# Layer 0 of a four-layer image kernel: windows cut from 8 x 8 blocks, q over 128 partitions, paced reload

## The chip, the cores and the metric

The kernel runs on the 8 cores of one Trainium2 chip. The batch has 8 images and each core computes one; the cores exchange nothing. The metric is the device time in microseconds (us) of the slowest core. Each core has TensorE (PE, matmuls into the eight banks of the accumulator memory PSUM), VectorE (DVE), ScalarE (ACT), GpSimd (POOL) and a queue of its own for DMA issues (SP), each with its own instruction stream, ordered against each other by semaphores. All data are float32.

## The reference

Four layers, each `x = x + layer(group_norm(x))`, over an image of 32 channels by 128 x 128. Only layer 0 is touched by the change:

```python
q = conv2d(conv2d(x, q_w, 0), q_dw, 1, groups=c)
kv = conv2d(conv2d(x, kv_w, 0), kv_dw, 3, groups=2 * c)
k, v = (kv[:, :c], kv[:, c:])
qp = patchify(q, PATCH)
kp = patchify(k, PATCH)
of = jnp.fft.fft2(qp) * jnp.fft.fft2(kp)
out = jnp.fft.ifft2(of).real.astype(x.dtype)
out = unpatchify(out)
mu = out.mean(axis=1, keepdims=True)
var = ((out - mu) ** 2).mean(axis=1, keepdims=True)
out = (out - mu) / jnp.sqrt(var + 1e-05) * ln_w[None, :, None, None] + ln_b[None, :, None, None]
out = out * v
out = conv2d(out, proj_w, 0) + proj_b[None, :, None, None]
```

That is: a 1x1 convolution and a depthwise one (3x3 for q, 7x7 for k and v), a product of the spectra of 8x8 patches of q and k, a norm over the channels, a multiplication by v, a projection. Layers 1 to 3 are groups of 3x3 convolutions with element-wise work between them.

## The kernel before

**Layout.** The 128 partitions hold four bands of 32 image rows, with 32 channels in each. Layer 0 works in two halves (`half` 0 is the upper 16 rows of each band, 1 the lower), each half in two groups of 16 channels (`cc`). So there are four parts (half, cc). A half has 64 patches of 8x8 in each of two patch rows.

**Windows.** The normalized image is cut into strips with overlap (`kvs`, `qs`): for each patch column 14 columns for kv, 10 for q. A window job is four matmuls that each take a 14-column piece of 8 or 6 rows as stationary operand (112 or 84 columns of it) and the 1x1 weights as moving operand (128 columns). So pixels come to lie on partitions and patches and channels in the free dimension. A job fills one bank; ACT copies it to `kvt` (line 824; for q to `qt`). There are 12 kv jobs for each part of half 0, 8 for each part of half 1, and 8 q jobs for each half: 56 jobs, 224 matmuls.

**Tables.** `make_tq` and `make_tk` (lines 445 and 459) build the tables `tq` and `tk`, which hold depthwise convolution and Fourier transform in one; `tv` comes ready from memory.

**Steps.** `patch_conv` runs 16 steps, four for each part. In a step PE makes the spectrum of k and, beside it in the other 64 columns of the array, the pixels of v (line 523), 4 channels by 128 patches in parts (0, 0), (0, 1), (1, 0) and 8 channels by 64 patches in (1, 1). It then makes the spectrum of q, with half of the channels on each half of the partitions (line 534). ACT copies k to `spec` in three pieces (line 837: 64, 32 and 32 partitions, since real and imaginary parts swap for the second half) and v to `vpix` in two (line 842). DVE multiplies `spec` by q in four pieces of 64 partitions (line 1088). POOL applies the norm's weights to v (`affine`, lines 1431 and 1432). The steps alternate between two pairs of banks, 4/5 and 6/7, so step n waits for the copies and the product of step n - 2.

**Norm and projection.** For each half, `inverse` (line 541) transforms back in four blocks, DVE centres (1098, 1100), ACT squares (854), DVE sums (1104), ACT takes the root (858), DVE inverts and scales (1110, 1113), POOL multiplies by v (`gate`, 1439), DVE or POOL adds (1116, 1444). PE transposes each block (572), ACT copies it (865), PE projects it (592). The x of half 1 is added on PE (`add_x`, 584). What PE does in each stage is written out by hand, and the other engines have their own hand-written orders.

**Reload.** When all strips are cut, SP loads x a second time in another arrangement, 2 MB in one DMA (line 405). DVE adds the projection's bias to it in eight operations (line 1203), between the norm of half 0 and the steps of half 1.

## Time and profile before

| | us |
|---|---|
| median of 3 runs (range) | 341.15 (340.86 to 341.5) |
| the profiled execution | 342.38 |
| its span, on the slowest core, 7 | 340.4 |
| spans of the eight cores | 336.1 to 340.4 |
| granted clock, mean of the cores | 0.974 to 0.98 |

The profile records one execution, of which the slowest core is shown. The span runs from the first to the last instruction, and the execution's own time is 2.0 us longer. One float32 matmul is recorded as two. "Idle before" names what ended a wait. The granted clock is 1.00 at 2.4 GHz and 0.50 at 1.2 GHz.

### The profile page before, as it was taken

To read this page: it belongs to the slowest core of one execution; us is meant where nothing else is said; L and a number is where in the kernel's file an instruction comes from. 1 tells how busy PE (TensorE), PEld (TensorE's weight loads), DVE (VectorE), ACT (ScalarE), POOL (GpSimd) and SP (SyncE) were. 2 spreads that over 40 slices of the span, in tenths; PEclk is the share of its full clock that TensorE was granted. 3 is DMA by queue.
4 is the path that set the end of the run, shared out by engine and by line. 5 is a ranking of instruction groups with operands and counts; after the bars stand their busy time and mean duration, and the time that the engine had idled before them with its cause. 6 is when DMAs were issued, how large, how long until landed. Compare 5 with 4: busy or idle time off the path is not lost.

```text
span 340.4 us, 8449 instructions; the slowest of 8 cores (336.1 to 340.4 us)
## 1 busy us (share of the span) xinstructions
PE 314.0 (92%) x3638; PEld 197.9 (58%) x3638; DVE 224.7 (66%) x432; ACT 158.1 (46%) x279; POOL 124.7 (37%) x165
## 2 busy tenths in 40 slices
PE   8499999988989997789999999997997799999996
PEld 3399999975978986467773333244432234533343
DVE  2731525078988648968536618998999897871455
ACT  1345279697749777349342043200865200386200
POOL 1340255035403335949320043320833475473100
PEclk9789999999999999979999999999999699999999
DMA  7999000006000004100000000000000000000033
GB/s 200 304 258 232 7 2 4 0 2 248 1 2 2 2 4 131 34 0 5 2 4 2 0 2 0 1 2 0 2 2 0 2 0 3 0 2 2 2 123 125
DMA packets 3270, 14.57 MB, mean 43 GB/s; under 512 B 382, under 2 KB 894, under 8 KB 2590
## 3 DMA queue, kind: packets, MB, share of 16 engines
q1 hardware_dynamic: 3186, 13.91, 13.8%
q8 instruction: 29, 0.48, 0.6%
q0 software_dynamic: 48, 0.13, 0.1%
q14 instruction: 7, 0.06, 0.1%
HBM read 11.94 MB, written 2.10 MB: 41 GB/s over the span
## 4 chain that ended last, share of the span: by engine, by line
PE 58%; DVE 24%; ACT 8%; issue 4%; DMA 3%; POOL 1%; SPq 1%; DVEq 0%; POOLq 0%
PE ps L603 25%; PE ps L482 8%; PE ps L618 6%; PE ps L523 5%; ACT arena L837 4%; DMA arena<-q_toeplitz 3%; DVE arena L1309 3%; DVE arena L1062 3%; DVE arena L1113 2%; PE ps L490 2%; PE ps L459 2%; PE ps L445 2%; DVE arena L1277 2%; DVE arena L1271 1%; DVE arena L1316 1%
## 5 line engine op out<-in xcount | busy, mean ns | idle before, releaser
L603 PE MATMUL ps<-arena,late 128*32 128x512 f32 (+3 forms) x840 | 86.4, 568 | 0.5 <-ACT arena L952 0.4
L603 PEld LDWEIGHTS ps<-arena,late 128*32 128x32 f32 x840 | 32.7, 110 | 52.5 <-issue 49.8
L1088 DVE TENSOR_TENSOR arena<-ps,arena 64x256 f32<-64x256 f32 x64 | 27.0, 423 | 28.2 <-ACT arena L837 27.7
L603 PE MATMUL ps<-arena,l3w 128*32 128x512 f32 (+3 forms) x432 | 41.7, 546 | 0.3 <-DVE arena L1062 0.3
L824 ACT ACTIVATE arena<-ps 112x512 f32<-112x512 f32 (+2 forms) x56 | 31.9, 595 | 19.2 <-PE ps L482 9.6
L819 ACT ACTIVATE arena<-xs,small 128x512 f32<-128x512 f32 (+2 forms) x27 | 18.1, 755 | 45.0 <-DVE small L1052 45.0
L482 PE MATMUL ps<-data,arena 128*112 128x128 f32 (+1 forms) x320 | 36.3, 274 | 0.2 <-DVE arena L1151 0.2
L482 PEld LDWEIGHTS ps<-data,arena 128*112 128x112 f32 (+1 forms) x320 | 35.2, 172 | 1.7 <-issue 1.6
L1407 POOL COPY arena<-arena 64x512 f32<-64x512 f32 x24 | 20.6, 860 | 38.2 <-DVE arena L1316 15.8
L523 PE MATMUL ps<-arena,tk 112*64 112x128 f32 (+3 forms) x320 | 31.6, 253 | 2.0 <-ACT arena L842 1.9
L603 PEld LDWEIGHTS ps<-arena,l3w 128*32 128x32 f32 x432 | 17.9, 108 | 24.4 <-issue 23.3
L837 ACT ACTIVATE arena<-ps 32x512 f32<-32x512 f32 (+1 forms) x48 | 28.2, 588 | 8.3 <-PE ps L523 7.3
L523 PE MATMUL ps<-arena,tv 112*64 112x128 f32 (+3 forms) x320 | 31.7, 253 | 0.0
L523 PEld LDWEIGHTS ps<-arena,tk 112*64 112x64 f32 (+1 forms) x320 | 28.7, 136 | 4.6 <-issue 2.3
L1431 POOL TENSOR_TENSOR arena<-arena,data 128x256 f32<-128x256 f32 x16 | 11.7, 729 | 49.1 <-ACT arena L842 49.1
L523 PEld LDWEIGHTS ps<-arena,tv 112*64 112x64 f32 (+1 forms) x320 | 28.7, 136 | 0.0
L1402 POOL TENSOR_SCALAR arena<-xs,small 64x512 f32<-64x512 f32 (+2 forms) x27 | 22.8, 853 | 0.9 <-DVE small L1052 0.9
L1062 DVE TENSOR_SCALAR arena<-xs,small 64x512 f32<-64x512 f32 (+2 forms) x27 | 21.4, 863 | 0.1
L618 PE MATMUL ps<-arena,late 128*32 128x192 f32 (+4 forms) x432 | 20.5, 352 | 0.3 <-DVE arena L1062 0.3
L618 PEld LDWEIGHTS ps<-arena,late 128*32 128x32 f32 x432 | 15.4, 111 | 5.8 <-issue 1.1
L1067 DVE COPY arena<-arena 64x512 f32<-64x512 f32 x24 | 10.6, 441 | 12.3 <-ACT arena L985 11.7
L424 PE MATMUL ps<-tk 128*128 128x512 f32 x30 | 17.1, 703 | 1.5 <-DVE tk L1153 1.5
(140 smaller groups left out, 484.7 us busy)
## 6 DMA issues: line engine op xcount, KB each, us to landing
xs<-x_rows SPq DMA_DIRECT2D x1, 2048.0 KB, 8.0
arena<-k_toeplitz SPq DMA_DIRECT2D x1, 1568.0 KB, 17.5
xs<-x_bands SPq DMA_DIRECT2D x3, 512.0 KB, 6.5
out<-xs SPq DMA_DIRECT2D x3, 512.0 KB, 2.8
late<-late_weights SPq DMA_DIRECT2D x1, 1376.0 KB, 26.9
tv<-v_table SPq DMA_DIRECT2D x1, 896.0 KB
arena<-experts SPq DMA_DIRECT2D x1, 720.0 KB, 6.9
tv<-v_table SPq DMA_DIRECT2D x1, 672.0 KB
```

What stands on the lines that cost most here:

```text
L424: nc.tensor.matmul(ps[:, bank, :], rows[:, 0:P], rows[:, 0:BANK], start=True, stop=True)
L482: last = nc.tensor.matmul(ps[0:m, job % WINDOW_BANKS, :].rearrange("p (c j g) -> p c j g", j=WJ, g=BLK)[:, :, j, :], kvs[:, WJ * wg + j, y ...
L523: last = nc.tensor.matmul(ps[NF * v:NF * (v + 1), b, c:BANK:nch], t[0:MKV[h], h, ch0 + c, :], kvt[0:MKV[h], s0:s1 + 1:s1 - s0, v, ch0 - CC ...
L603: last = nc.tensor.matmul(ps[C * r:C * (r + 1), n if bank is None else bank, W * q.start:W * q.stop], w[:, r, dx, :], buf[:, q0 + q.start: ...
L618: last = nc.tensor.matmul(o, w[:, r, dx, :], eighths(buf[:, q0 + q.start:q0 + q.stop, x0:x0 + W])[:, :, :, s0:s1], start=(dx == 0), stop=( ...
L819: nc.scalar.activation(nin[0][:, q0:q1, LEFT:LEFT + W], xq[:, q0:q1, :], ACT.Identity, bias=nmr, scale=rstd).then_inc(nin_a, 1)
L824: nc.scalar.activation(to, bank, ACT.Copy).then_inc(win_ev, 1)
L837: last = nc.scalar.activation(spec[to:to + p1 - p0, :, sub, ch0:ch0 + nch], bank[p0:p1], ACT.Copy)
L1062: nc.vector.tensor_scalar(nin[1][64:P, q0 + 1:q1 + 1, LEFT:LEFT + W], xq[64:P, q0:q1, :], rstd[64:P, :], nmr[64:P, :], ALU.mult, ALU.add). ...
L1088: last = nc.vector.tensor_tensor(part, bank[NF * s:NF * (s + 1)], part, ALU.mult)
L1402: nc.gpsimd.tensor_scalar(nin[1][0:64, q0:q1, LEFT:LEFT + W], xq[0:64, q0:q1, :], rstd[0:64, :], nmr[0:64, :], ALU.mult, ALU.add).then_inc ...
L1407: nc.gpsimd.tensor_copy(inner(hid[1], n, 0, 0, 64), inner(hid[0], n, 0, 0, 64)).then_inc(hid_l, 1)
```

## The change

- **Blocks for kv.** The normalized image is stored in `xn` as blocks of 8 x 8 pixels, shifted by the halo of 3, five rows of blocks (`N_PIECES`) by 18. A window matmul takes two neighbouring blocks as stationary operand (128 columns, no overlap) and makes 1x1 convolutions for pairs that begin at an even block; a patch's 14 x 14 window lies in 2 x 2 blocks. The right edge has its own small job (SIDE). 24 kv jobs remain of 40, with 90 matmuls; the q jobs stay 16 with 64.
- **Copies for odd patches.** Odd patches need the pair (odd, even). SP copies it from `kvt` to `kvt`, from the upper 64 partitions to the lower and the other way (`odd_windows`), two DMAs of 64 partitions by 4.6 KB for each piece, 20 in all. The odd steps of a part wait for them (`odd_land`).
- **Steps.** All 16 steps are of 8 channels by 64 patches. k and v use 128 rows of both tables. q is computed for every channel on both halves of the partitions, for which `tq` holds half of its columns a second time (ACT copies them, `tq_swap`). ACT makes two k copies, DVE one product of 128 partitions.
- **Order.** All windows of part (0, 0) come before the k table. The windows of (0, 1) and (1, 0) stand between the eight steps of half 0 (`BETWEEN`). The steps of half 1 run even patches of both channel groups first, then odd ones. A transposed block now mixes even and odd patches.
- **Loads.** `k_toeplitz` and `v_table` grow from 1568 KB each to 2048 KB each. The late weights move from the first loads to behind the last k and v matmuls. x is reloaded in eight DMAs of 256 KB, each behind a step, and POOL adds the bias (`bias_x`). Three memsets of POOL move into its normalization of layer 1.

```diff
-PIECES = [(0, 8), (8, 16), (16, 24), (0, 8), (8, 14)]
...
-MKV = [PATCH * WIN, (WIN - PATCH) * WIN]
+N_PIECES = GR // PATCH + 1
+MKV = [2 * PATCH * PATCH] * 2
...
+NEW_PIECES = (1, 2, 0), (3, 4)
...
 def window_jobs(half, cc):
-    kv = [(i, wg) for wg in range(NWG) for i in HALF_PIECES[half]]
-    q = [(len(PIECES) + quarter, wg) for quarter in range(2) for wg in range(NWG)]
-    return kv + q if cc == 0 else kv
...
+    kv = [(KV, i, mg) for mg in range(2) for i in NEW_PIECES[half]]
+    kv.insert(len(NEW_PIECES[half]), (SIDE, NEW_PIECES[half], None))
+    return kv + [(Q, row, wg) for wg in range(NQP // NWP) for row in range(2)] if cc == 0 else kv
...
+STEP_ORDER = [(0, cc, step) for cc in range(2) for step in range(STEPS)]
+STEP_ORDER += [(1, cc, 2 * odd + step) for odd in range(2) for cc in range(2) for step in range(2)]
...
+BETWEEN = spread(FIRST_JOB[0, 1], END_JOB[0, 1], STEPS) + spread(FIRST_JOB[1, 0], END_JOB[1, 0], STEPS)
...
-            sp.dma_start(late[:, :], late_data_in).then_inc(late_land, 16)
...
-            sp.dma_start(xs[:, 0:PIX], rows_in).then_inc(x_land, 16)
+
+            def odd_windows(part):
+
+                for i in NEW_PIECES[part[0]]:
+                    even, odd = (kvt_flat[:, slot(i, part[1]), e] for e in range(2))
+                    sp.wait_ge(win_ev, piece_jobs(part, i))
+                    sp.dma_start(odd[0:NF], even[NF:P]).then_inc(odd_land[part], 16)
+                    sp.dma_start(odd[NF:P, 0:C * NE - BLK], even[0:NF, BLK:]).then_inc(odd_land[part], 16)
+
+            def x_rows(n):
+
+                sp.wait_ge(kv_full, n + 1)
+                sp.dma_start(flat(n), rows_in[:, BANK * n:BANK * (n + 1)]).then_inc(x_land[n], 16)
+
+            odd_windows((0, 0))
...
+            for n in range(STEPS - 1):
+                x_rows(n)
+            odd_windows((0, 1))
+            for n in range(STEPS - 1, CH):
+                x_rows(n)
+            odd_windows((1, 0))
+            odd_windows((1, 1))
 
             sp.wait_ge(kv_full, 4 * STEPS)
+            sp.dma_start(region(LATE + N_LATE_CONST, N_LATE_DATA), late_data_in).then_inc(late_land, 16)
...
+                if odd:
+                    pe.wait_ge(odd_land[part], 32 * len(NEW_PIECES[half]))
+                    if half == 1:
+                        pe.wait_ge(odd_land[0, cc], 32 * len(NEW_PIECES[0]))
+                else:
+                    pe.wait_ge(win_ev, FIRST_JOB[part] + N_KV[part])
+                if half == 1:
+                    pe.wait_ge(win_ev, N_JOBS)
+                for c in range(NCH):
+                    for h in range(2):
+                        for v, t in ((0, tkv), (1, tvv)):
+                            last = nc.tensor.matmul(ps[NF * v:NF * (v + 1), b, c:BANK:NCH], t[:, h, ch0 + c, :],
+                                                    kvt[:, slot_pair(half, cc, h), odd, v, ch0 - CC * cc + c, 0:NEO],
+                                                    start=h == 0, stop=h == 1)
                 last.then_inc(kv_full, 1)
                 if n >= 2:
                     pe.wait_ge(spec_ready, n - 1)
-                for i in range(nch // 2):
+                pe.wait_ge(win_ev, END_JOB[half, 0])
+                for c in range(NCH):
                     for s in range(2):
-                        c = ch0 + nch // 2 * s + i
-                        last = nc.tensor.matmul(ps[NF * s:NF * (s + 1), b + 1, i:BANK // 2:nch // 2],
-                                                tqv[0:MQ, c, :], qt[0:MQ, c, :, sub], start=True, stop=True)
+                        last = nc.tensor.matmul(ps[NF * s:NF * (s + 1), b + 1, c:BANK:NCH], tqv[0:MQ, ch0 + c, NRE * s:NRE * s + NF],
+                                                qt[0:MQ, ch0 + c, :, sub], start=True, stop=True)
                 last.then_inc(q_full, 1)
...
                 if half == 0:
-                    pe.wait_ge(z_dve, b + 1)
...
-                elif b < LB - 1:
-                    pe.wait_ge(z_pool, b + 1)
+                    pe.wait_ge(z_dve, 2 * (b // 2) + 2)
                 else:
-                    pe.wait_ge(z_dve, LB + 1)
...
+                    pe.wait_ge(z_pool, LB - 1)
+                    if b >= 2:
+                        pe.wait_ge(z_dve, LB + 1)
...
+            windows(0, END_JOB[0, 0])
+            make_tk()
             pe.wait_ge(vtab_land, 32)
             pe.wait_ge(tk_ev, TK)
-            for step in range(STEPS):
-                patch_conv(0, 0, step)
-            windows(0, 1)
-            for step in range(STEPS):
-                patch_conv(0, 1, step)
-            for n in range(len(JOBS[1, 0])):
-                window_job(1, 0, n)
-                if n == 2:
-                    inverse_early()
...
+            for n in range(2 * STEPS):
+                patch_conv(n)
+                windows(*BETWEEN[n])
+            inverse_early()
+            windows(FIRST_JOB[1, 1], N_JOBS)
+            for n in range(2 * STEPS, 3 * STEPS - 1):
+                patch_conv(n)
+            for bs in ((0, 1), (2, 3)):
+                for b in bs:
+                    transposes(0, b)
+                patch_conv(3 * STEPS - 1 + bs[0])
+                for b in bs:
+                    project(0, b)
+                patch_conv(3 * STEPS + bs[0])
             for b in range(2):
                 inverse_late(b)
...
+            patch_conv(4 * STEPS - 1)
...
-                for p0, p1, to in ((0, NF, 0), (NRE, NF, NF), (0, NRE, NF + NRE)):
-                    last = nc.scalar.activation(spec[to:to + p1 - p0, :, sub, ch0:ch0 + nch], bank[p0:p1], ACT.Copy)
...
+                for s in range(2):
+                    last = nc.scalar.activation(spec[NF * s:NF * (s + 1), :, sub, ch0:ch0 + NCH], bank[0:NF], ACT.Copy)
                 last.then_inc(k_ev, 1)
...
+                dve.wait_ge(k_ev, n + 1)
+                nc.vector.tensor_tensor(part, bank, part, ALU.mult).then_inc(spec_ready, 1)
...
-            dve.wait_ge(x_land, 16)
-            for n in range(CH):
-                nc.vector.tensor_scalar(flat(n), flat(n), d("proj_b"), None, ALU.add).then_inc(x_biased, 1)
...
+                    if l == 1 and step == 3:
+
+                        pool.wait_ge(proj_full, 2 * LB)
+                        nc.gpsimd.memset(feat[0][:, :, 0:FIRST_PHASE[0], 0], 0.0)
+                        nc.gpsimd.memset(feat[0][:, :, FIRST_PHASE[0]:, NI], 0.0)
+                        nc.gpsimd.memset(feat[1][0:64, NQ], 0.0).then_inc(feat_pads, 1)
+                        pool.wait_ge(feat_pads, 1)
...
+            def bias_x(n):
+
+                pool.wait_ge(x_land[n], 16)
+                nc.gpsimd.tensor_scalar(flat(n), flat(n), d("proj_b"), None, ALU.add).then_inc(x_biased, 1)
```

PE at the start of layer 0, before: tables of q, windows of kv, table of k, windows of q, then the steps (line 523).

```order
L445 MATMUL ps<-arena 100x128 x16
L482 MATMUL ps<-data,arena 112x32x4 x48
L459 MATMUL ps<-arena 112x128 x16
L459 MATMUL ps<-arena 84x128 x16
L490 MATMUL ps<-data,arena 100x32x4 x32
L523 MATMUL ps<-arena,tk 64x128
```

The same place after: line 558 is a kv window matmul, 562 a side block, 569 a q window, 533 the k table, 598 a step.

```order
L518 MATMUL ps<-arena 100x128 x16
L558 MATMUL ps<-data,arena 128x32x4 x12
L562 MATMUL ps<-data,arena 128x128 x3
L558 MATMUL ps<-data,arena 128x32x4 x12
L569 MATMUL ps<-data,arena 100x32x4 x32
L533 MATMUL ps<-arena 128x128 x32
L598 MATMUL ps<-arena,tk 64x64
```

The q windows moved ahead of the k table, so nothing stands between the table and the first step any more, and 48 kv matmuls became 27.

DVE behind the last step products of half 1, before: products are line 1088, centring is 1098 and 1100, variance 1104, scaling 1110 and 1113.

```order
L1098 TENSOR_REDUCE small<-ps 128x16
L1100 SCALAR_TENSOR_TENSOR arena<-small,ps 128x512
L1104 TENSOR_REDUCE small<-ps 128x16 x2
L1088 TENSOR_TENSOR arena<-ps,arena 64x2x32x4 x4
L1110 RECIPROCAL small<-small 128x16
L1113 TENSOR_TENSOR arena<-arena,small 128x512
L1088 TENSOR_TENSOR arena<-ps,arena 64x2x32x4 x4
L1110 RECIPROCAL small<-small 128x16
L1113 TENSOR_TENSOR arena<-arena,small 128x512
L1098 TENSOR_REDUCE small<-ps 128x16
```

The same place after: products are line 1148, centring 1157 and 1159, variance 1163, scaling 1169 and 1173.

```order
L1157 TENSOR_REDUCE small<-ps 128x16
L1159 SCALAR_TENSOR_TENSOR arena<-small,ps 128x512
L1148 TENSOR_TENSOR arena<-ps,arena 128x2x32x8
L1163 TENSOR_REDUCE small<-ps 128x16 x2
L1169 RECIPROCAL small<-small 128x16
L1173 TENSOR_TENSOR arena<-arena,small 128x512
L1169 RECIPROCAL small<-small 128x16
L1173 TENSOR_TENSOR arena<-arena,small 128x512
L1157 TENSOR_REDUCE small<-ps 128x16
```

The last product is one operation instead of four and stands ahead of the variances, where before the last two stood among the scalings.

## Rows read from the trace of the kernel before

**Rows 1.** The page: busy time by engine, and POOL's normalization over 64 partitions.
```profile
PE 314.0 (92%) x3638; PEld 197.9 (58%) x3638; DVE 224.7 (66%) x432; ACT 158.1 (46%) x279; POOL 124.7 (37%) x165
...
L1402 POOL TENSOR_SCALAR arena<-xs,small 64x512 f32<-64x512 f32 (+2 forms) x27 | 22.8, 853 | 0.9 <-DVE small L1052 0.9
```

**Rows 2.** PE's timeline at the start: start, us, engine, line, shapes, records.
```profile
21.02 10.64 PE L482 MATMUL ps<-data,arena 128*112 128x128 f32 x96
31.50 7.15 PE L459 MATMUL ps<-arena 128*112 128x128 f32 x64
38.48 7.15 PE L490 MATMUL ps<-data,arena 128*100 128x128 f32 x64
```

**Rows 3.** The chain that ended last, steps of half 1: start, us, what.
```profile
100.13 1.90 PE ps L523 x32
102.03 0.44 PE ps L534 x8
...
120.59 1.87 PE ps L523 x64
122.46 0.47 PE ps L534 x16
```

**Rows 4.** ACT's timeline in the steps of part (0, 0), then queued window copies.
```profile
50.20 1.80 ACT L837 ACTIVATE arena<-ps 64x512 f32<-64x512 f32 x3
52.02 0.77 ACT L842 ACTIVATE arena<-ps 64x256 f32<-64x256 f32 x2
52.82 1.80 ACT L837 ACTIVATE arena<-ps 64x512 f32<-64x512 f32 x3
...
58.06 2.55 ACT L824 ACTIVATE arena<-ps 112x512 f32<-112x512 f32 x5
```

**Rows 5.** DVE's timeline: products, the norm of half 0, bias additions, an addition.
```profile
50.89 0.86 DVE L1088 TENSOR_TENSOR arena<-ps,arena 64x256 f32<-64x256 f32 x2 [0.62 <-ACT arena L837]
...
82.10 0.69 DVE L1098 TENSOR_REDUCE small<-ps 128x16 f32<-128x512 f32 x1 [1.18 <-PE ps L541]
...
99.34 3.26 DVE L1203 TENSOR_SCALAR xs<-xs,data 128x512 f32<-128x512 f32 x8
...
104.81 0.69 DVE L1122 TENSOR_TENSOR xs<-ps,xs 128x512 f32<-128x512 f32 x1
```

**Rows 6.** PE's timeline: the inverses of half 0, the last of half 1.
```profile
80.97 3.65 PE L541 MATMUL ps<-arena,const 128*64 128x512 f32 x16 [0.84 <-DVE arena L1088]
...
135.95 1.94 PE L541 MATMUL ps<-arena,const 128*64 128x512 f32 x8 [1.20 <-DVE arena L1088]
```

**Rows 7.** Timelines of PE and DVE in the tail of half 1.
```profile
140.81 1.95 PE L592 MATMUL ps<-arena,data 128*32 128x128 f32 x64
144.53 0.66 PE L572 MATMUL ps<-const,arena 128*128 128x128 f32 x4 [1.77 <-POOL arena L1444]
...
146.40 3.56 PE L592 MATMUL ps<-arena,data 128*32 128x128 f32 x64
...
137.14 0.69 DVE L1098 TENSOR_REDUCE small<-ps 128x16 f32<-128x512 f32 x1
...
143.34 1.69 DVE L1113 TENSOR_TENSOR arena<-arena,small 128x512 f32<-128x512 f32 x1
```

**Rows 8.** Windows in the tail: busy time and records by engine, PEclk, DMA share, GB/s.
```profile
145.50:146.00 0.50, 0.19 (x2) 0.19 (x3) 0.50 (x2) 0.33 (x1) 0.00 (x0) 1.00 0.00 0
146.00:146.50 0.50, 0.50 (x8) 0.33 (x11) 0.50 (x2) 0.00 (x0) 0.00 (x0) 0.83 0.00 0
...
149.50:150.00 0.50, 0.50 (x13) 0.19 (x6) 0.00 (x0) 0.23 (x1) 0.00 (x0) 0.75 0.00 0
```

**Rows 9.** Windows of the late loads (constants, experts), and issues to landing.
```profile
134.00:135.00 1.00, 0.75 (x2) 0.00 (x0) 0.84 (x2) 0.99 (x2) 0.54 (x1) 1.00 1.19 473
136.00:137.00 1.00, 1.00 (x6) 0.43 (x8) 0.96 (x2) 0.00 (x0) 1.00 (x2) 1.00 1.01 207
...
xs<-x_rows SPq DMA_DIRECT2D x1, 2048.0 KB, 8.0
...
out<-xs POOLq DMA_DIRECT2D x1, 128.0 KB, 2.2
```

More of the change, by code:

```diff
@@ L46 @@
 JP = W // PATCH
+NJB = JP + 2
 NPAT = 2 * JP * BLK
@@ new lines, in window_job @@
+            def window_job(n):
+                (half, cc), (kind, i, group) = JOBS[n]
+                bank = ps[:, JOB_BANK[n], :]
+                if jobs_in_bank(JOB_BANK[n], n):
+                    pe.wait_ge(win_ev, jobs_in_bank(JOB_BANK[n], n))
+                if kind == KV:
+                    if cc == 0 and group == 0:
+                        xn_ready(i)
+                    for m in range(WJ):
+                        at = P * (WJ * group + m)
+                        last = nc.tensor.matmul(bank.rearrange("p (c j g) -> p c j g", j=WJ, g=BLK)[:, :, m, :],
+                                                xn_flat[:, i, at:at + P], wkv[:, cc], start=True, stop=True)
+                elif kind == SIDE:
+                    for at, piece in enumerate(sorted(i)):
+                        last = nc.tensor.matmul(bank[:, P * at:P * (at + 1)], xn_flat[:, piece, P * NM:P * (NM + 1)], wkv[:, cc],
+                                                start=True, stop=True)
@@ L493, in window_job @@
-                last.then_inc(win_full, 1)
-            def windows(half, cc):
-                for n in range(len(JOBS[half, cc])):
-                    window_job(half, cc, n)
-            def patch_conv(half, cc, step):
-                end = FIRST_JOB[half, cc] + len(JOBS[half, cc])
-                n = step_number(half, cc, step)
-                ch0, nch, sub = step_part(half, cc, step)
-                b = 4 + step % 2 * 2
+                    y0 = PATCH * patch_row(half, i)
+                    for m in range(WJ):
+                        j = 2 * (WJ * (group % 2) + m) + group // 2
+                        last = nc.tensor.matmul(bank[0:MQ].rearrange("p (c j g) -> p c j g", j=WJ, g=BLK)[:, :, m, :],
+                                                qs[:, j, y0:y0 + WINQ, :].rearrange("p y x -> p (y x)"), wq, start=True, stop=True)
@@ L505, in patch_conv, with windows @@
+                last.then_inc(win_full, 1)
+            def windows(first, end):
+                for n in range(first, end):
+                    window_job(n)
+            def patch_conv(n):
+                half, cc, step = STEP_ORDER[n]
+                part = half, cc
+                ch0, sub = step_part(cc, step)
+                odd = step // 2
+                b = 4 + n % 2 * 2
                 if n >= 2:
@@ L834, in patch_conv, with windows @@
+            def windows(first, end):
+                for n in range(first, end):
+                    window_job(n)
+            def patch_conv(n):
+                half, cc, step = STEP_ORDER[n]
+                ch0, sub = step_part(cc, step)
+                bank = ps[:, 4 + n % 2 * 2, :].rearrange("p (q n c) -> p q n c", c=NCH, q=2)
                 act.wait_ge(kv_full, n + 1)
-                for p0, p1, to in ((0, NF, 0), (NRE, NF, NF), (0, NRE, NF + NRE)):
-                    last = nc.scalar.activation(spec[to:to + p1 - p0, :, sub, ch0:ch0 + nch], bank[p0:p1], ACT.Copy)
-                    if to == 0:
-                        last.then_inc(k_first, 1)
+                for s in range(2):
+                    last = nc.scalar.activation(spec[NF * s:NF * (s + 1), :, sub, ch0:ch0 + NCH], bank[0:NF], ACT.Copy)
@@ new lines, in _ @@
+            for n, bank in enumerate(TABLE_BANKS):
+                c0 = BANK // NF * n
+                act.wait_ge(tq_ev, n + 1)
+                nc.scalar.activation(tqv[0:MQ, c0:c0 + BANK // NF, NF:], ps[0:MQ, bank, :].rearrange("p (c m) -> p c m", m=NF)[:, :, 0:NRE],
+                                     ACT.Copy).then_inc(tq_swap, 1)
+            windows(0, END_JOB[0, 0])
+            for n in range(2 * STEPS):
+                patch_conv(n)
+                windows(*BETWEEN[n])
+            squares(0, 0)
@@ L931, in _ @@
+            for b in range(LB):
                 transposed(1, b)
@@ L1180, in _ @@
             batch_norms()
[L1181 to L1192 removed]
+            for n in range(2 * STEPS):
+                product(n)
             center(0, 0)
```

518 lines of the change are left out of this document (239 added, 279 removed).

## The prediction, made before the changed kernel ran

> **What bounds the kernel now.** The page's first part comes first: TensorE (PE) is busy 92% of the span, but a share says nothing about one stage [rows 1]. Only layer 0 is changed, and it ends with its last projection at 149.96 us, 146.40 plus 3.56 [rows 7]. So I read PE's timeline and the chain up to there. It is matmuls back to back for most of that time. The exception is the end of each half, where the layer norm runs on VectorE (DVE) and PE has little to do. Layer 0 is thus bound by PE, with the norm of half 1 as a tail behind it. The sum counts PE's work anew and walks it forward to the places where another engine ends last.
>
> **Removed: window matmuls.** One window matmul (128 columns, kv or q) stands in the trace as two records. 96 records start at 21.02 and the next group at 31.50 [rows 2]: 10.48 us for 48 matmuls, 0.218 each. Before there are 160 for kv and 64 for q; after, 80 for kv blocks, 10 for side blocks and the same 64 for q. 70 fewer make 15.3 us less on PE.
>
> **Added: shorter and more numerous step matmuls.** A step of 128 columns costs 1.90 + 0.44 = 2.34 us [rows 3]. The changed step has the form that part (1, 1) has already, 8 channels by 64 columns: 1.87 us for k and v [rows 3]. Its q has 16 matmuls instead of 8, since every row group is now filled; 8 cost 0.47 [rows 3], so 0.94. A step is 2.81 us, where both forms cost 2.34 before. Sixteen steps: 45.0 against 37.5, 7.5 us more. 128 rows in the place of 112 and 84 I take at nothing: both of these are in the 1.87. Net work on PE: 7.8 us less.
>
> **ScalarE (ACT) and DVE in a step.** ACT makes three k copies (1.80 us) and two v copies (0.77), so a step comes every 2.6 us, later than PE's 2.34: in runs of steps ACT sets the pace [rows 4]. With two k copies it is 1.20 + 0.77 = 1.97, well below 2.81. DVE's four products over 64 partitions take 2 x 0.86; one over 128 x 512 should cost what an addition of that form costs, 0.69 [rows 5]. Neither bounds a step after the change, and a window job between the steps costs ACT 0.51 us (2.55 for five [rows 4]) and PE 0.87. These edits bring nothing beyond the pace that PE's 2.81 sets; it is their cover.
>
> **The walk.** The first 59 window matmuls run from 21.0 to 33.9, the 32 of the k table (7.0 [rows 2]) to 40.9. Before, the q windows covered the last table copy; now PE waits for it, its drain and 0.69 and two signals, 1.2: 42.1 (before, the steps begin at 38.48 + 7.1 = 45.6). Eight steps (22.5) with 77 window matmuls between them (16.8): 81.4. Inverses of half 0, 3.65 [rows 6]: 85.0. Windows of (1, 1), 18 matmuls, 3.9, with the last copy exposed, 0.8: 89.7. Before, the steps of half 1 begin at 100.13 [rows 3]. Then eight steps (22.5), the transposes (2.1) and projections (4 x 1.0) of half 0 between them, four inverses (3.7) and two additions of x (2.0): the last inverse ends at 123.9. Before, it ends at 137.9 [rows 6]: 14.0 earlier.
>
> On the way the norm of half 0 has to keep up. On DVE it starts about 1.1 behind the first inverse, 82.5, and takes what it takes before, from 82.1 to the bias additions at 99.3 [rows 5], plus three products of 0.69 that stand in it: 102. PE wants its first two blocks at 98 (ready at some 95) and the other two at 107: covered, by 3 to 5 us. GpSimd (POOL) takes over the additions of the projection's bias, which cost DVE 3.26 us [rows 5]; there at most 0.85 each (a row of 64 partitions [rows 1]), between products that come every 4 to 5 us: covered.
>
> **The tail of half 1.** The last product is at 120.7, the first two variances at 121.9, two scalings of 1 to 1.7 us each follow, and the second pair of blocks is centred from 124.6; before, from 137.14 [rows 7], so 12.5 earlier. From there the chain on DVE is the same. But the transposes now mix even and odd patches, so even the first waits for three blocks from POOL, before's 144.5 [rows 7]: 132.0. Before, two transposes and two projections are done by then. Now all four wait, and an addition of x stands between the first two: 4 transposes 2.3, one addition 0.9, 4 projections at 1.95 for two [rows 7] 3.9, waits for their copies 0.3, in all 7.4: 139.4.
>
> **The clock in the tail.** PE has nothing to do from 124.9 to 132.0. Before, it is idle for 1.77 us and nearly so until 145.8 [rows 7]; the granted clock falls from 1.00 to 0.50 (2.4 to 1.2 GHz) at about 146.2 and is back at 149.7 [rows 8], and two projections take 3.56 us in place of 1.95 [rows 7]. It comes back 3.9 us after PE is busy again; I take 4 to 5.5 us at half clock behind 132.0, which lose 2 to 2.7, less what lies beside copies: 1.9. Layer 0's projections end at 141.3, against 149.96. The Trainium skill, "TensorE: Matmul & The Clock Gate", section "What's actually happening", says that the gate follows how busy the array has been lately; by that rule the longer pause costs, as it does in the row.
>
> **Loads.** The late weights are now loaded behind the last k and v matmuls, at some 119. 2 MB land in 8.0 us [rows 9], so by 129 with the constants, and are wanted at 145: nothing. The longer tables (1 MB more, at the same rate 4 us, while the late weights are no longer in their way) are wanted at 34 and 42: nothing.
>
> **Sum.** 149.96 - 141.3 = 8.7 us. Layers 1 to 3 are as before, but for three memsets in POOL's normalization, where it is ahead of PE. The profiled execution took 342.38 us (span 340.4), so it would be 333.7; the median of the runs, 341.15, is 1.23 below it: **332.5**.
>
> **Rivals.**
> (a) The copies between partition halves land late. The odd steps of part (0, 1) want six copies of 295 KB, four of them issued after the last window copy at 59.7; they are wanted at 69.5. No row shows a copy from SBUF to SBUF. The nearest are loads: 473 GB/s over 128 partitions, 207 over 64, with the DMA engines full in both [rows 9]. At 207, the nearer, four take 5.7 us and some 2 to land (a 128 KB store takes 2.2 in all [rows 9]): 67.4, 2 us in time, and at 473 more. PE waits below 150 GB/s. At 60 it waits 12 us there and 14 at part (0, 0), whose six have 17.6 us: 332.5 + 26 = **358**. It is slower than before from about 90 GB/s downward. For it: a path that no row shows, and small slack at one place. Against: both nearest rows. The Trainium skill, "SBUF — State Buffer", section "Door 1: The DMA port swizzle", says that 64 partitions get about half the rate of 128; the two rows agree, and by it the copies are in time.
> (b) The clock stays at half through the tail: 7.4 us of work become 14.8, 5.5 more than taken, **338**. For it: the longest pause of layer 0. Against: it came back within 4 us of work.
> (c) The clock does not fall, or all scalings run at 0.69 us and not at 1.69 (before has both; [rows 7] shows the long one): 2 us more gained, **330.5**.
> (d) The change doesn't do what it says: the savings on ACT and DVE are off the chain, and the shorter matmuls or the alternation of steps and jobs cost what the windows give. 0.5 us more in each of 16 steps gives 8 back: **340.5**.
>
> **Chances.** Main case 0.60 (its own range 330.5 to 335.5), (b) or small waits of 3 to 6 us 0.14, (c) 0.11, (d) 0.06, (a) 0.09, of which 0.05 end slower. A measurement of this kernel tells about 0.2% from no change. Faster 0.88, same 0.03, slower 0.09 (with a part of (d)). The range takes in the nearer part of (c), (b) and the small stalls of (a): 329.5 to 338.0.
>
> **What would show it.** Right: steps of 2.8 us on PE with no wait for ACT; the first at 42, the last inverse of layer 0 at 124, the last projection at 141 to 142; the clock at 0.50 for some 4 us behind 132. Wrong: PE idle before an odd step, released by a DMA (a); projections at half clock to the end (b); a step of k and v other than 1.87 us (d); PE waiting for DVE or ACT between 85 and 115.

## The result, and the profile after

| | before | after |
|---|---|---|
| median of the runs | 341.32 us (340.86 to 341.93, 4 runs) | 337.52 us (336.89 to 338.42, 4 runs) |
| ratio | | 0.989, 95% interval 0.987 to 0.991 |
| profiled execution (its span) | 342.38 (340.4) | 338.42 (336.7) |
| first window matmul to the end of layer 0's last projection, mean of the 8 cores | 128.8 us (128.7 to 129.0) | 126.4 us (125.6 to 127.0) |
| from there to the last instruction, by core | 186.8 to 190.5 | 187.1 to 188.0 |

The forecast was 332.5: 8.7 us less, all of it in layer 0. Measured are 3.8 us less, under half of the forecast, and 2.4 of them in layer 0. In several of the runs below two or four cores had a granted clock of 0.81 from about 240 us on, in layers 1 to 3, which the edits don't touch, some 15 us longer in all (the kernel before, executed beside them, also took 353 us at times), so totals are given from executions without it (whole groups and even norm early have none), and edits are judged by layer 0.

The page of the changed kernel, busy time of the engines, two of its DMA queues and the new copies (KB each, median us to landing); they answer to [rows 1] and [rows 9].

```profile
PE 308.5 (92%) x4234; PEld 194.8 (58%) x4234; DVE 203.3 (60%) x370; ACT 137.5 (41%) x252; POOL 137.6 (41%) x181
...
q1 hardware_dynamic: 5856, 20.78, 21.6%
q8 instruction: 33, 0.54, 0.7%
...
arena<-arena SPq DMA_DIRECT2D x10, 288.0 KB, 4.8
arena<-arena SPq DMA_DIRECT2D x10, 287.0 KB, 5.4
```

PE is busy 5.5 us less but issues 596 records more. The copies between partition halves land in about 5 us; PE waits for none of them.

The chain that ended last, core 7 of the changed kernel: start, us, what. It answers to [rows 2, 3, 6, 7]. Line 598 is a step's k and v, 607 its q, 558, 562 and 569 window matmuls (two records each), 615 inverses, 645 transposes, 658 an addition of x, 666 projections.

```profile
25.94 6.99 PE ps L569 x64
32.92 7.15 PE ps L533 x64
40.07 0.83 issue
40.90 2.09 PE ps L598 x64
...
45.01 2.02 PE ps L598 x64
47.02 0.93 PE ps L607 x32
47.96 1.98 PE ps L558 x16
49.94 2.02 PE ps L598 x64
51.95 0.93 PE ps L607 x32
...
57.59 2.00 PE ps L558 x16
59.59 0.02 issue
59.61 0.61 ACT arena L890
60.22 0.14 issue
60.35 2.08 PE ps L598 x64
...
80.54 3.67 PE ps L569 x32
84.21 3.58 PE ps L615 x16
...
95.80 1.48 PE ps L598 x50
97.28 1.27 issue
98.56 0.62 PE ps L598 x13
99.18 0.93 PE ps L607 x32
100.12 1.87 PE ps L598 x64
```

Three things are to be seen. A step's k and v take 2.02 us behind a window job and 1.87 behind another step (the row at 100.12; before, 1.87 in [rows 3]). Eight window matmuls between steps take 1.98, 0.248 each; the 32 at 25.94 take 6.99, 0.218 each, which is the figure of [rows 2]. And inside step 9 PE does nothing for 1.27 us, with no releaser.

What the DMA engines did beside step 9, on the same core: busy us and records of PE, PEld (weight loads), DVE, ACT, POOL, then PEclk (the granted clock), DMA share, GB/s.

```profile
94.00:96.00 2.00, 2.00 (x76) 2.00 (x73) 1.93 (x4) 1.08 (x2) 1.07 (x1) 1.00 0.97 252
96.00:98.00 2.00, 1.28 (x44) 1.15 (x40) 1.97 (x4) 1.35 (x4) 1.23 (x3) 1.00 0.81 221
```

They are nearly full, with the copies for the odd patches.

The same walk against the forecast, each counted from its first window matmul (21.0 in the forecast, 19.75 on this core):

| stretch | forecast | core 7 | mean of 8 cores |
|---|---|---|---|
| to the first step | 21.1 | 21.2 | |
| to the first inverse | 60.4 | 64.4 | 64.3 |
| first inverse to the end of the last | 42.5 | 45.0 | 44.8 |
| from there to the last projection's end | 17.4 | 17.0 | 17.3 |
| together | 120.3 | 126.4 | 126.4 |

So 3.9 us are missing in the first eight steps with their windows, 2.3 in the second eight, and nothing in the tail.

### The profile page after: what moved, and what is told of

It reads as the page before. It is cut to its first block, busy times and chain, and to the rows that moved or that the text cites. A ratio compares the mean times of both kernels' runs of the same rounds, so it can differ in the third digit from the quotient of the medians.

```text
span 336.7 us, 9611 instructions; the slowest of 8 cores (333.2 to 336.7 us)
## 1 busy us (share of the span) xinstructions
PE 308.5 (92%) x4234; PEld 194.8 (58%) x4234; DVE 203.3 (60%) x370; ACT 137.5 (41%) x252; POOL 137.6 (41%) x181
## 4 chain that ended last, share of the span: by engine, by line
PE 67%; DVE 20%; issue 4%; DMA 3%; ACT 2%; POOL 2%; SPq 1%; DVEq 0%; POOLq 0%
PE ps L677 25%; PE ps L598 9%; PE ps L692 6%; PE ps L558 6%; PE ps L569 4%; PE ps L607 4%; DMA arena<-q_toeplitz 3%; DVE arena L1347 3%; DVE arena L1124 3%; PE ps L533 2%; PE ps L518 2%; PE ps L666 2%; DVE arena L1315 2%; PE ps L645 2%; DVE arena L1309 1%
## 5 line engine op out<-in xcount | busy, mean ns | idle before, releaser
L677 PE MATMUL ps<-arena 128*32 128x512 f32 (+3 forms) x840 | 84.5, 559 | 0.4 <-ACT arena L1014 0.4
L677 PEld LDWEIGHTS ps<-arena 128*32 128x32 f32 x840 | 31.4, 109 | 52.5 <-issue 48.7
L598 PE MATMUL ps<-arena,tk 128*64 128x64 f32 x512 | 33.2, 223 | 2.4 <-ACT arena L890 1.6
L598 PE MATMUL ps<-arena,tv 128*64 128x64 f32 x512 | 33.3, 223 | 1.3 <-issue 1.3
L598 PEld LDWEIGHTS ps<-arena,tk 128*64 128x64 f32 x512 | 31.2, 138 | 4.9 <-issue 4.2
L598 PEld LDWEIGHTS ps<-arena,tv 128*64 128x64 f32 x512 | 31.2, 138 | 1.4 <-issue 1.4
L912 ACT ACTIVATE arena<-ps 64x512 f32<-64x512 f32 x32 | 18.9, 590 | 29.3 <-PE ps L598 29.1
L692 PE MATMUL ps<-arena 128*32 128x192 f32 (+4 forms) x432 | 20.6, 352 | 0.3 <-DVE arena L1124 0.3
L558 PE MATMUL ps<-data,arena 128*128 128x128 f32 x160 | 20.1, 279 | 0.0
L558 PEld LDWEIGHTS ps<-data,arena 128*128 128x128 f32 x160 | 18.6, 192 | 1.2 <-issue 0.8
L692 PEld LDWEIGHTS ps<-arena 128*32 128x32 f32 x432 | 14.9, 111 | 6.4 <-issue 1.1
```

The lines of the kernel that those rows point to most:

```text
L558: last = nc.tensor.matmul(bank.rearrange("p (c j g) -> p c j g", j=WJ, g=BLK)[:, :, m, :], xn_flat[:, i, at:at + P], wkv[:, cc], start=Tru ...
L598: last = nc.tensor.matmul(ps[NF * v:NF * (v + 1), b, c:BANK:NCH], t[:, h, ch0 + c, :], kvt[:, slot_pair(half, cc, h), odd, v, ch0 - CC * c ...
L677: last = nc.tensor.matmul(ps[C * r:C * (r + 1), n if bank is None else bank, W * q.start:W * q.stop], w[:, r, dx, :], buf[:, q0 + q.start: ...
L692: last = nc.tensor.matmul(o, w[:, r, dx, :], eighths(buf[:, q0 + q.start:q0 + q.stop, x0:x0 + W])[:, :, :, s0:s1], start=(dx == 0), stop=( ...
L912: last = nc.scalar.activation(spec[NF * s:NF * (s + 1), :, sub, ch0:ch0 + NCH], bank[0:NF], ACT.Copy)
```

## The experiments

All start from the changed kernel. The measure is the mean over the 8 cores of three stretches, from the first window matmul on, as in the table above; "tail" is the one from the end of the last inverse to the end of the last projection. The totals of "copies paced", "whole groups, copies first", "x loads late" and "half 1 without copies" are of one execution each.

| run | to the first inverse | to the end of the last | tail | layer 0 | total |
|---|---|---|---|---|---|
| changed kernel | 64.3 | 44.8 | 17.3 | 126.4 | 337.5 |
| whole groups | 65.1 | 44.2 | 17.3 | 126.6 | |
| half 1 without copies | 64.2 | 43.4 | 17.8 | 125.4 | 336.1 |
| even norm early | 64.2 | 44.4 | 15.1 | 123.6 | |
| warm pause | 64.2 | 44.4 | 15.3 | 123.9 | 335.4 |
| copies paced | 64.2 | 44.3 | 17.7 | 126.1 | 337.5 |
| whole groups, copies first | 65.3 | 43.8 | 17.3 | 126.5 | 337.3 |
| the same with the tail's edits | 65.0 | 44.1 | 13.1 | 122.2 | 334.0 |
| paced, with the tail's edits | 64.2 | 44.2 | 13.1 | 121.5 | 332.4 |
| windows up front | 62.5 | 44.2 | 17.3 | 123.9 | 335.7 |
| the same with the tail's edits | 62.6 | 44.3 | 13.1 | 120.0 | 331.8 |
| x loads late | 61.3 | 44.0 | 17.3 | 122.7 | 334.4 |
| the same with the tail's edits | 61.4 | 43.9 | 13.1 | 118.4 | 329.9 |

### Whole groups: are the window jobs dearer for standing between steps?

```diff
-BETWEEN = spread(FIRST_JOB[0, 1], END_JOB[0, 1], STEPS) + spread(FIRST_JOB[1, 0], END_JOB[1, 0], STEPS)
+BETWEEN = [(FIRST_JOB[0, 1], END_JOB[0, 1])] + [(0, 0)] * (2 * STEPS - 2) + [(FIRST_JOB[1, 0], END_JOB[1, 0])]
```

> Edit: the 7 window jobs of part (0, 1) all run after step 0, and the 13 of part (1, 0) after step 7, instead of 1, 2, 2, 2 and 3, 3, 3, 4 between the steps. Same matmuls. Theory (switching): in the changed kernel a window matmul between steps costs 0.243 us, in a run 0.218, about 0.22 us more per group whatever its size, and the step beside it 2.95 in place of 2.81. With six groups fewer, steps 0 to 7 with their windows take 43.24 us less 6 x 0.35 = 2.1, and the wait of 0.78 for the last window copy ahead of step 4 is gone too: about 40.4 from the first step to the first inverse. All of it reaches the end of layer 0, so 334.6 in all. Rival (rate): the matmuls are slower because of what runs beside them, the copies between partition halves and the other engines' traffic, and not for their neighbours: only the wait goes, 42.4 us. Rival (pace): ACT and the order of the copies take over, no gain or a loss.

No gain: 65.1 us. But the matmuls did get shorter. Its chain on core 3:

```profile
52.27 1.87 PE ps L598 x64
54.14 0.93 PE ps L607 x32
...
62.88 0.58 PE ps L607 x19
63.46 2.68 issue
66.14 0.51 PE ps L607 x10
```

Steps are 2.80 us, and the 50 window matmuls ahead of the inverses take 11.20, 0.224 each, nearly as the forecast had them. What they save is lost where PE stands still, 2.68 us here and 1.5 to 3.2 in one piece on the other cores. The windows of that place (columns as above) show what runs beside it:

```profile
60.00:62.00 2.00, 2.00 (x76) 2.00 (x72) 0.18 (x1) 1.84 (x4) 2.00 (x2) 1.00 1.06 248
62.00:64.00 2.00, 1.46 (x52) 1.32 (x46) 0.51 (x1) 1.19 (x3) 1.34 (x3) 1.00 1.00 221
64.00:66.00 2.00, 0.00 (x0) 0.00 (x0) 0.00 (x0) 0.87 (x3) 0.00 (x0) 1.00 1.00 309
66.00:68.00 2.00, 1.86 (x63) 1.86 (x64) 0.69 (x1) 0.00 (x0) 1.49 (x1) 1.00 0.14 51
```

The DMA engines are full with copies and loads of x until about 66, and PE goes on when they are free. On three other cores PE then also waits 0.6 to 0.9 us for a copy that an odd step needs. The third rival (no gain or a loss) had the outcome, and with these late copies a small part of the reason; neither it nor the theory had the pause. The switching cost is real, and a second cost takes its place.

### Half 1 without copies: what is PE waiting for?

```diff
-                    sp.dma_start(odd[0:NF], even[NF:P]).then_inc(odd_land[part], 16)
...
+                    n = None if part[0] == 0 else 32
+                    sp.dma_start(odd[0:NF, 0:n], even[NF:P, 0:n]).then_inc(odd_land[part], 16)
```

The second copy of each pair likewise. The odd patches of half 1 are then computed from old windows, so this kernel only serves to time the rest.

> Edit: the eight copies between partition halves of parts (1, 0) and (1, 1) are cut from 1152 to 32 columns, so the odd patches of half 1 are computed from old windows. Every wait stays. Theory: the idle time of 1.27 us inside step 9, which has no releaser, is PE waiting for its instructions, whose loading stands behind these copies; without them it is under 0.3. The matmuls beside the copies keep their rate, 0.243 us for a window matmul between steps. Rival: the idle time has to do with the place in the program and stays; second rival: the copies also slow the window matmuls, which then fall to 0.22 in the groups after steps 4 to 7.

The idle time in step 9 is gone on six of the cores and 0.2 to 0.3 us on two, where under 0.3 was expected, and the stretch is 43.4 us on the mean. PE beside the same place on core 7:

```profile
94.00:96.00 2.00, 2.00 (x76) 2.00 (x73) 1.93 (x4) 1.03 (x2) 1.02 (x1) 1.00 0.06 8
96.00:98.00 2.00, 2.00 (x76) 2.00 (x74) 1.97 (x3) 1.40 (x4) 1.23 (x2) 1.00 0.03 8
```

The first stretch, whose windows stand between steps 4 to 7 beside the shortened copies of part (1, 0), is 64.2 as before: the copies slow no matmul. They delay something that PE needs without a semaphore. The queue that only brings instructions (q8 in the page above) moves 33 packets in 0.54 MB, 16 KB each. The 4234 matmul records of PE with their weight loads make 128 and 128 for each packet; the kernel before has 3638 and 29 packets. So this queue is PE's. The packets' own times settle it. In the changed kernel PE resumes in step 9 on every core 1.4 to 1.7 us after a packet of this queue has ended (core 0: 98.69 and 100.18). In the traces of the changed kernel and the twelve kernels made from it PE has 163 pauses of more than 0.12 us with no releaser between the first step and the last. Every one ends 1.1 to 1.8 us after such a packet, though the packets lie 3.2 us apart or more, and all of them fall at six places of PE's program, 125 to 127 records apart or three times that. The Trainium skill, "Runtime: NRT & Kernel Launch", section "Instruction fetch mechanics", says that each engine streams its instructions in blocks of 16 KiB (256 instructions) over a DMA queue of its own, and that crossing into the next block is mostly hidden. The block's size agrees with the row. That the crossing is hidden these traces bear out only where the DMA engines have little else to do; beside the copies it cost PE up to 1.6 us in the changed kernel.

### Even norm early

```diff
                 patch_conv(3 * STEPS - 1 + bs[0])
+                if bs[0]:
+                    for b in range(2):
+                        inverse_late(b)
                 for b in bs:
                     project(0, b)
                 patch_conv(3 * STEPS + bs[0])
-            for b in range(2):
-                inverse_late(b)
```

DVE, ACT and GpSimd follow: centring before the last two additions of the projection, squares before step 14's copies, gates before its products.

> Edit: the first two inverses of half 1, which need only steps 8 to 11, go from behind step 14 to behind step 13, ahead of two projections; on DVE their centring and first variance go ahead of the last two additions of the projection, the second variance ahead of product 14, one scaling ahead of product 15; ACT's squares and GpSimd's gates go with them. Theory: DVE sets the end of layer 0, from product 14 at 121.2 to the last block at 138.6 without a pause but 1.95 us; work worth 4.5 us is moved to where DVE waits, so the second pair is centred from 128.6 instead of 131.0 and the last transposes and projections end 2.4 us earlier, 335.1 in all. Rival: the second pair is centred earlier, but the additions of the projection and product 14 come late, PE waits for product 15, and less than 1 us is left. Rival: the scalings now run beside GpSimd's gates and take 1.69 instead of 0.69, which gives 1 us back.

The tail is 15.1 in place of 17.3 us, 2.2 less where 2.4 were expected. DVE on core 4, with its idle time before the row:

```profile
126.36 0.69 DVE L1150 TENSOR_TENSOR arena<-ps,arena 128x512 f32<-128x512 f32 x1 [0.69 <-ACT arena L913]
126.97 0.25 DVE L1171 RECIPROCAL small<-small 128x16 f32<-128x16 f32 x1
127.25 1.11 DVE L1175 TENSOR_TENSOR arena<-arena,small 128x512 f32<-128x512 f32 x1
128.93 0.69 DVE L1159 TENSOR_REDUCE small<-ps 128x16 f32<-128x512 f32 x1 [0.57 <-PE ps L615]
```

Behind product 15 (126.36) only one scaling is left, and the centring of the odd pair waits 0.57 us for the inverse.

### Warm pause

```diff
+            add_x(2)
+            pe.wait_ge(spec_ready, 4 * STEPS)
+            keep_warm(2 * LB - 1, 7)
             for bs in ((0, 1), (2, 3)):
                 for b in bs:
-                    if b < 2:
+                    if b == 1:
                         add_x(b + 2)
```

> Edit: seven matmuls whose result nobody reads are put into the pause of PE ahead of the last transposes (128 x 512 each, into a bank that is free there). Theory: the granted clock stays at 1.00 in the tail; in the changed kernel it is 0.50 from 135 to 140, transposes take 1.09 and an addition of x 1.91 us there. They fill about 6.0 of the 7.2 us of pause, and the four transposes, the addition and the four projections take 6.9 instead of 8.76 us: 1.9 us less, 335.6 in all. Rival: they end later than the transposes are ready and push them, or the clock falls in the rest of the pause all the same: no change.

Same windows on core 7, first of the changed kernel, then of this one:

```profile
136.00:138.00 2.00, 0.60 (x3) 0.61 (x4) 1.93 (x4) 0.00 (x0) 1.26 (x1) 0.50 0.08 17
138.00:140.00 2.00, 2.00 (x5) 0.87 (x4) 0.62 (x1) 0.60 (x1) 0.00 (x0) 0.50 0.00 0
```

```profile
136.00:138.00 2.00, 1.50 (x8) 0.97 (x9) 1.69 (x2) 0.60 (x1) 0.45 (x1) 1.00 0.00 0
138.00:140.00 2.00, 2.00 (x65) 1.84 (x66) 0.47 (x1) 0.60 (x1) 0.00 (x0) 1.00 0.00 0
```

The granted clock stays at 1.00 (2.4 GHz) where it was 0.50 (1.2 GHz). The tail is 15.3 on every core, 2.0 less where 1.9 were expected, and the total 335.4, 2.1 less (ratio to before 0.984, 0.981 to 0.987). The addition of x that the edit moves stood in the pause already in the changed kernel (129.1 to 130.2 us on core 7), so the 2.0 price the low clock, 1.9 in the forecast.

### Copies paced

```diff
                     sp.wait_ge(win_ev, piece_jobs(part, i))
+                    if part == (1, 1) and i == NEW_PIECES[1][-1]:
+                        sp.wait_ge(kv_full, 2 * STEPS + 2)
```

> Edit: of the four copies between partition halves of part (1, 1), the last two wait for step 9; nothing else. Theory (instructions behind the copies): PE stands still inside step 9 (1.27 us on core 7, 1.6 on others) while the copies keep the DMA engines full from 94 to 98; in two portions of some 2.5 us with a pause between them, loaded instructions last, and the stretch from the first inverse to the last falls from 44.8 us (mean of the cores) to the 43.3 that it took with the copies cut short: 336.0 in all. Rival: two copies in a row are enough to hold the instructions back, and the pause of PE is split into two of half the length: 44.8 as before. Rival: the odd windows come too late for step 12 and PE waits there for a DMA.

44.3 us, against 44.8 in the changed kernel, but 44.4 in the two runs before, which leave these copies as they were; so no gain can be told. PE still stands in step 9, once, for 0.7 to 1.0 us on six cores and 0.3 on two. In the three kernels with unpaced copies it stood there for 0 to 1.6 us, depending on the core. The first expectation (43.3) fails, and the second is nearest, though the pause isn't split: two copies hold a packet back already.

### Whole groups with the copies first, and with the tail's edits

The windows as in the first run; copies of part (0, 1) ahead of all loads of x; copies of part (1, 1) paced. The second kernel adds the early norm and five matmuls in the pause.

> Edit: the windows of part (0, 1) after step 0 and of part (1, 0) after step 7, as in the run with whole groups; its copies of part (0, 1) are issued at once, ahead of all loads of x, so that they run beside the windows, and those of part (1, 1) are paced. Theory (switching and instructions): in the run with whole groups the matmuls did take less, steps 2.80 and windows 0.224 to 0.230, and PE stood still for up to 2.7 us while DMA engines were full; with the copies out of the way the first step to the first inverse takes 40.4 us, against 42.99 to 43.4 in the changed kernel, and the next stretch 43.3. Rival: the eight loads of x alone, or the copies beside the windows, hold the instructions back as much: 42 to 43 us. The state of lower clock that two or four cores of the run with whole groups had from 240 us on is judged apart, by the cores without it.

> Edit: whole groups, paced copies, the norm of even patches early, and five matmuls without use in the pause that is left ahead of the last transposes. Theory: the gains add, since each is on PE's path: 2.4 in the first stretch, 1.5 in the second, 2.4 + 1.5 in the tail, together 7.8 us less in layer 0 than the changed kernel's 126.4: 118.6; the whole 329.7 if layers 1 to 3 keep their 187.5. Rival: the early norm of the even patches needs products that now come sooner while the bias additions on GpSimd and the loads of x do not, and 2 us are lost again. Rival: in layers 1 to 3 the clock of some cores falls to 0.81, as with whole groups and with the early norm, and the slowest core ends at 345.

They take 65.3 and 65.0 us. From the first step to the first inverse that is 43.2 to 44.9 us, where the theory had 40.4 and the rival 42 to 43: the rival's cause, and more than its price. The six copies now run beside steps 1 to 3, with DMA shares of 0.95 to 1.07 from 50 to 60 us on core 0, and PE stands for 2.1 to 3.5 us in all. The tail's edits add up, 13.1 us on every core (17.3 less 2.2 and 2.0). Layer 0 misses the 118.6 expected by 3.6 us, all of it ahead of the tail.

### Paced, with the tail's edits

> Edit: as the one with everything, but with the windows spread between the steps as in the changed kernel. Theory: 1.5 (paced copies) + 2.4 (early norm) + 1.5 (no low clock in the tail) = 5.4 us less in layer 0 than 126.4: 121.0, 332.1 in all. Rival: the low clock of layers 1 to 3 that came with the early norm comes here too, some 345; then it follows when layer 0 ends, not from how its windows are grouped.

121.5 us and 332.4 (two executions), 0.5 and 0.3 short of the expectation; the pacing was to bring 1.5 and brought at most 0.6, and the tail gave more than expected. What the rival says of layers 1 to 3 stays open.

### Windows up front: no copy beside a run of steps

```diff
-            windows(0, END_JOB[0, 0])
+            windows(0, END_JOB[0, 1])
             make_tk()
```

Likewise on ACT; SP issues the copies of part (0, 1) behind those of (0, 0); the windows of part (1, 0) stand behind step 7; the copies of part (1, 1) are paced as above.

> Edit: the seven window jobs of part (0, 1) run before the k table and not between steps 0 to 3, with their copies between partition halves during the table; the thirteen of part (1, 0) after step 7; the last two copies of part (1, 1) paced. So steps 0 to 7 stand in a row with only loads of 256 KB beside them. Theory (both costs are real and trade): without full DMA engines PE's instructions arrive in time, at 16 KB for 127 matmuls, which the new steps use up in 3.7 us; without neighbours a step is 2.81 and a window matmul 0.22. From the first window to the first inverse: 21.15 + 27 x 0.22 + 8 x 2.81 + 50 x 0.22 = 60.6, where the changed kernel takes 64.2 and both runs with whole groups 64.4 to 66; layer 0 takes 126.4 - 3.6 - 0.4 = 122.4, 333.5 in all. Rival: the instructions cannot keep up with steps in a row in any case (eight of them use 48 KB in 22.5 us), PE stands still for 1.5 us and more as before and 62 to 63 come out. Rival: GpSimd, with two products and an addition of bias for each step (some 2.9 us), falls behind, and something waits for it at the first gates.

> Edit: the one before, with the norm of the even patches early and the five matmuls in the pause of the tail. Theory: the gains add: 122.4 - 2.4 - 1.9 = 118.1 us for layer 0 (the same tail on the spread windows gave 121.5), 329 in all. Rival: with the first stretch shorter, the bias additions of x on GpSimd or the norm of half 0 are late for the transposes and the additions, and the total stays at 331 to 332.

62.5 us: 1.8 less than the changed kernel, half of the 3.7 expected. Steps are 2.80 us, the copies are gone, and PE still stands for 0.4 to 1.8 us in these eight steps (on core 0 in steps 4 and 7). The rival, that the instructions can't keep up in any case, is as good as the theory after this run. With the tail's edits layer 0 takes 120.0 us where 118.1 were expected, and the total is 331.8 (ratio 0.972, 0.970 to 0.975). Its rival named that total, but for GpSimd and the norm of half 0 being late; what is seen is these pauses and, on four cores, 1.0 us in which PE waits for a product of DVE.

### x loads late: the two told apart

```diff
-                sp.wait_ge(kv_full, n + 1)
+                sp.wait_ge(kv_full, 2 * STEPS)
```

Everything else is as with the windows up front; GpSimd adds the bias behind its products of half 0.

> Edit: as the run with the windows of part (0, 1) up front, but all eight loads of x wait for step 7 (they were issued one a step), and GpSimd adds the bias to the first six after its products of part (0, 1). Steps 0 to 7 now have no DMA beside them but the loading of instructions. With the loads PE stood still for 1.3 to 2.3 us in these steps (35.94, 35.12, 35.39 ... us from step 0 to the first inverse, of which 33.6 are matmuls). Theory (the loads of x delay the instructions): 33.7 on every core, the whole 1.6 us less than with the loads, 334.1. Rival (the steps use up instructions faster than they are brought, whatever else runs): PE stands still for 1.3 to 2.3 us all the same, about 1 us at the same two places in steps 4 and 7.

> Edit: the one before with the norm of the even patches early and the five matmuls in the pause of the tail. Theory: 331.8 less 1.6: 330.2. Rival: the loads of x, now behind step 7, stand beside the copies of part (1, 0) and the bias additions come late for the projections' additions: 332 or more. If instructions are the limit by themselves, 331.8 as with the loads spread.

Steps 0 to 7 on core 0, the chain:

```profile
47.45 2.08 PE ps L598 x64
49.53 0.93 PE ps L607 x32
50.47 1.87 PE ps L598 x64
52.33 0.93 PE ps L607 x32
...
67.27 1.87 PE ps L598 x64
69.13 0.93 PE ps L607 x32
70.06 1.98 PE ps L558 x16
72.05 0.45 PE ps L562 x4
72.49 1.79 PE ps L558 x16
74.28 6.99 PE ps L569 x64
81.27 3.58 PE ps L615 x16
```

Not one pause: 33.75 to 33.9 us from step 0 to the first inverse on five of the eight cores, where 33.7 were expected. On two others PE waited 1.0 us for a product of DVE (35.0), and one has a single pause of 0.2 us for instructions (34.2). With the loads it was 34.5 to 35.9. So loads of 256 KB, one a step, do hold back the instructions, and the steps by themselves hardly outrun them. In step 9, beside the copies of half 1 and the loads of x that now stand there, four cores still have pauses of 0.4 to 1.2 us. The total with the tail's edits is 329.9 us (two executions), the shortest of all: 11.2 less than the kernel before took beside it (341.1) and 7.7 less than the changed kernel.

## Why the prediction was wrong in size

**The walk is the step that failed.** It read "Eight steps (22.5) with 77 window matmuls between them (16.8): 81.4". Both prices came from rows in which the operation stands behind its like: 48 window matmuls in a row [rows 2], a step behind a step [rows 3]. The changed kernel alternates. In its chain from step 0 to the first inverse, 43.3 us on core 7, the steps take 24.0 (22.5 forecast: 0.15 more for k and v behind a job, and some longer ones), the windows 18.6 (16.8 forecast: about 0.22 more for each of the eight groups), and a wait for the last window copy ahead of step 4 takes 0.8, which I had counted once, at part (1, 1), but which comes twice. Together 4.0. Whole groups show that the switching itself costs: with the same matmuls regrouped, a step takes 2.80 and a window matmul 0.224. That the forecast's prices hold for runs is shown by the last pair of runs: first window to first inverse in 60.9 us on the best cores, against 60.4 forecast.

**The second eight steps** lost 2.3: PE stands in step 9 (1.27 on core 7, 0.3 to 1.6 on others), waiting for its instructions, a term that the walk did not have, and five of these steps stand behind another job, 0.15 each; the rest is within the rounding of the forecast. No rival named the loading of instructions. Rival (a) looked at the copies for what they deliver, and that was in time; their harm was to another queue.

**Rival (d)** came true in kind: alternation took back some 4 us (1.5 and 1.8 in the first eight steps, 0.75 in the second) of the 7.8 that PE's work was to fall by. It was priced at 0.5 us a step, 340.5 in all, and given 0.06; measured are 3.9 us over the first eight steps, the wait included, which is 0.49 a step, and 0.29 over the second. The 6.1 us of layer 0 that were not gained, less the 1.4 that came elsewhere (below), lead from 332.5 to 337.2.

**What held.** The removed window matmuls, two k copies and one product operation a step: no wait for ACT at a step but the two for window copies, none for DVE. The first step at 21.2 us behind the first window (21.1). The norm of half 0 was in time. One price beside it was wrong: GpSimd's eight bias additions were taken at "at most 0.85 each" from a row of 64 partitions and measure 1.56 each over 128. DVE waited 4.5 us for them ahead of the first addition of the projection (core 7), and made it up before product 14, so no engine on the path saw it. That step held by the slack behind it, and not by its price. The tail: 17.3 against 17.4, with the pause of PE 7.2 us (7.1), and the low clock worth 2.0 (1.9).

**Outside layer 0.** 1.4 of the 3.8 us are not layer 0's. From the last projection to the end, before takes 186.8 to 187.0 us on three cores and 188.6 to 190.5 on five; after takes 187.1 to 188.0 on all. The slowest core of before has a granted clock of 0.83 between 260 and 280 us, its core 0 one of 1.00. Why fewer cores dip after the change was not tested, and stays open. No term of the forecast had these 1.4 us; without them the total would be some 338.9, outside the 329.5 to 338.0 that was given, so that it lies inside is luck.

## What to carry to other kernels

A price read from a run of equal matmuls is a lower bound when the change puts other shapes between them: look for a row in the trace where the shapes alternate, here some 0.2 us for each window group and 0.15 for the step behind it. Count the matmul records that a change adds, and how fast they are used up: where small matmuls run back to back, keep copies and loads out of that stretch, and let them run beside the long ones. Before trimming an engine, look which instructions in the tail could have been done earlier: moving 4.5 us of norm into DVE's idle time brought nearly as much (2.2 us) as the whole change did in layer 0 (2.4).

## What the runs showed of the hardware

- **Instructions can be the bound on PE.** A packet of 16 KB holds about 127 matmul records with their weight loads: with the windows up front, from one pause (record 54 of step 4) to the next (record 19 of step 7) are 253 records, two packets. A step has 96 records in 2.80 us, so a packet lasts 3.7 us; in the steps of before, 40 records in 2.34 us, it lasts 7.4 [rows 3]. With DMA engines at a share of 1.0 PE stood for up to 3.2 us; with a load of 256 KB a step, for 0.4 to 1.8 in eight steps; with neither, it had no such pause on seven cores and one of 0.2 on the eighth.
- **Copies between partition halves.** 288 KB over 64 partitions land in 4.8 to 5.4 us (medians of the changed kernel), and a stretch nearly full of them moves 252 GB/s at a DMA share of 0.97 (94 to 96 us above), more than the 207 of the nearest load [rows 9].
- **The clock.** Seven matmuls without use in a pause of 7.2 us kept the granted clock at 1.00 and were worth 2.0 us.
